# A two-layer transformer block on 8 cores: modulation columns on VectorE, layer 1's stacks by DMA, and another order of all steps

**Trace summary.** One profiled execution on the slowest core, in us unless ns is written; L12 is line 12 of the kernel. 1 busy time (PEld: TensorE's weight loads), 2 busy tenths in 40 slices (PEclk: granted clock), 3 DMA queues, 4 the chain that ended last, 5 costly groups with the idle time before them and its releaser, 6 DMA issues.

```text
span 276.7 us, 4908 instructions; the slowest of 8 cores (270.3 to 276.7 us)
## 1 busy us (share of the span) xinstructions
PE 243.1 (88%) x1803; PEld 159.1 (57%) x1803; DVE 167.3 (60%) x344; ACT 115.7 (42%) x234; POOL 81.3 (29%) x180
## 2 busy tenths in 40 slices
PE   0589899999997999998998988999999797874996
PEld 0645465353634545557864677786666575443884
DVE  2524994679767657665146898526677836488300
ACT  2024234445456647764522323544426644251431
POOL 4645111061322401631304753102012554502200
PEclk9999997799989999999999999999999959999799
DMA  6980995012004401180000012002330220000000
GB/s 149 266 251 0 125 257 208 1 49 71 3 1 139 167 0 41 13 314 0 1 2 0 0 47 69 0 2 75 109 86 5 66 93 2 0 0 2 0 19 19
DMA packets 12082, 18.36 MB, mean 66 GB/s; under 512 B 1623, under 2 KB 8987, under 8 KB 11803
## 3 DMA queue, kind: packets, MB, share of 16 engines
q1 hardware_dynamic: 12059, 18.06, 23.4%
HBM read 14.12 MB, written 0.26 MB: 52 GB/s over the span
## 4 chain that ended last, share of the span: by engine, by line
PE 66%; DVE 21%; issue 4%; DMA 4%; ACT 2%; POOL 1%; SPq 0%; DVEq 0%; ACTq 0%; POOLq 0%
PE PB L1086 23%; PE A L1086 14%; PE R L1086 12%; PE OA L1086 10%; DVE nmax L828 7%; DMA x<-in_x 2%; DMA qst<-mrow 2%; PE MI L1086 2%; DVE stat L744 2%; DVE tok L755 1%; DVE cmax L937 1%; DVE wide L938 1%; PE MI L1341 1%; DVE cqt L954 1%; DVE x L870 1%
## 5 line engine op out<-in xcount | busy, mean ns | idle before, releaser
L1033 ACT ACTIVATE ring<-A 128x512 f32<-128x512 f32 x96 | 52.1, 595 | 42.9 <-PE A L1086 33.7
L828 DVE TENSOR_REDUCE nmax<-R 128x1 f32<-128x512 f32 (+1 forms) x96 | 61.7, 684 | 10.8 <-PE R L1086 10.2
L1086 PE MATMUL R<-kst,qst 96*128 96x512 bf16 (+1 forms) x128 | 33.7, 336 | 3.3 <-DVE nmax L828 2.3
L1086 PE MATMUL A<-qst,kst 99*128 99x256 bf16 (+1 forms) x256 | 32.0, 255 | 2.4 <-DMA qst<-mrow 2.0
L647 POOL TENSOR_SCALAR mpart<-nmax 128x8 bf16<-128x8 f32 x16 | 3.2, 197 | 90.8 <-DVE nmax L828 55.9
L1086 PE MATMUL OA<-ring,vaug 128*32 128x256 f32 (+1 forms) x512 | 29.3, 347 | 0.0
L1086 PEld LDWEIGHTS A<-qst,kst 99*128 99x128 bf16 x256 | 18.8, 101 | 16.0 <-issue 4.5
L596 POOL TENSOR_SCALAR rstd<-mv 128x2 f32<-128x2 f32 (+1 forms) x12 | 2.4, 197 | 61.1 <-DVE mv L747 61.1
L1086 PEld LDWEIGHTS R<-kst,qst 96*128 96x128 bf16 x128 | 10.8, 98 | 16.3 <-DVE nmax L828 9.2
L1086 PEld LDWEIGHTS OA<-ring,vaug 128*32 128x32 f32 x512 | 13.7, 113 | 10.2 <-issue 5.8
L1068 ACT ACTIVATE wide<-wide 128x512 f32<-128x512 f32 x12 | 7.6, 631 | 16.7 <-DVE wide L938 16.7
(11 more groups left out here) (196 smaller groups left out, 448.6 us busy)
## 6 DMA issues: line engine op xcount, KB each, us to landing
w<-in_w SPq DMA_DIRECT2D x8, 512.0 KB, 5.7
ada_b<-in_ada_b SPq DMA_DIRECT2D x2, 1024.0 KB, 10.1
w_pqc<-in_pqc SPq DMA_DIRECT2D x2, 768.0 KB, 7.8
qst<-qpart SPq DMA_DIRECT2D x24, 64.0 KB, 2.6
rowv<-in_rowv SPq DMA_DIRECT2D x2, 640.0 KB, 7.6
kst<-kpart SPq DMA_DIRECT2D x18, 64.0 KB, 2.6
ada_a<-in_ada_a SPq DMA_DIRECT2D x2, 512.0 KB, 7.1
w_qk<-in_qk SPq DMA_DIRECT2D x2, 512.0 KB, 8.3
```

Of the source, the lines that this page charges most:

```text
L828: e.tensor_reduce(to, r, AX.X, ALU.max, negate=True).then_inc(s_max, 1)
L1033: e.activation(ring[:, m % RING, :], A[:, m % 2, :], ACT.Exp).then_inc(exp_done, 1)
L1086: return e.matmul(o, l, r, start=start, stop=stop, skip_group_check=True)
```

**Starting point.**

| | before |
|---|---|
| time, median of 3 runs (lowest to highest) | 277.25 us (275.4 to 278.2) |
| profiled execution: its own time / its span | 278.74 us / 276.7 us |
| spans of the eight cores | 270.3 to 276.7 us |
| busy share: PE, PEld, DVE, ACT, POOL | 88%, 57%, 60%, 42%, 29% |
| chain that ended last: PE, DVE, issue, DMA | 66%, 21%, 4%, 4% |
| moved by DMA | 18.36 MB |

**Task.**

```python
mod = silu(c) @ W_mod + b_mod
shift_a, scale_a, gate_a, shift_m, scale_m, gate_m = split(mod, 6)
q, k, v = heads((ln(x) * (1 + scale_a) + shift_a) @ W_qkv + b_qkv)
x = x + gate_a * (softmax(q @ k.T * HD ** -0.5) @ v @ W_proj + b_proj)
qc = ln(x) @ W_qc + b_qc
kc, vc = split(ctx @ W_kvc + b_kvc)            # layer 1: ln(ctx)
x = x + softmax(qc @ kc.T * HD ** -0.5) @ vc @ W_cproj + b_cproj
h = gelu((ln(x) * (1 + scale_m) + shift_m) @ W_mlp1 + b_mlp1)
x = x + gate_m * (h @ W_mlp2 + b_mlp2)
```

**Patch.** The shift and scale columns of the modulation come from VectorE: weights are stored transposed, and each of four operations for a block multiplies 128x256 weights by the broadcast silu(c) and sums along the row. The gates stay on TensorE, from a transfer of their own. The own half of layer 1's first query and key chunks goes to the stacks by DMA, and spreads 12 to 19, with their second set of 0/1 matrices, are gone. The matrices' memset stands at the start, and the whole of `STEPS` is in another order.

```diff
-          ("k", 4, "v"), ("q", 2, "s"), ("k", 5, "s"), ("k", 6, "v"), ("q", 3, "s"), ("k", 7, "s"),
-          ("k", 0, "v"), ("q", 0, "s"), ("k", 1, "v"), ("q", 1, "s"), ("k", 2, "v"), ("q", 2, "s"), ("k", 3, "v"), ("q", 3, "s"))
-SPREAD0 = 12
+          ("k", 4, "v"), ("q", 2, "s"), ("k", 5, "s"), ("k", 6, "v"), ("q", 3, "s"), ("k", 7, "s"))
...
-silu, stat1 0, load x 0, stat1 1, norm1 0, load cols 0, load const 0, load x 1, norm1 1, turn1 0, prep 0, sel 0,
-load mod_a 0, load qk 0, load v 0, load rows 0, load ones 0, load mod_b 0, load context 0, xt 0, turn1 1, xt 1, k 0,
-k_parts 0, q 0, q_parts 0, k 1, q 1, spread 0, spread 1, k_parts 1, v 0, load kv 0, spread 2, spread 3, rows 0 0,
...
-cross_turn 1 1 0, cross_turn 1 1 1, k 2, cross_av 1, k_parts 2, q 2, cross_norm 1 0, cross_norm 1 1, q_parts 4, k 3,
-k_parts 3, q 3, v 2, q_parts 5, spread 12, cross_proj 1, spread 13, spread 14, rows 8 0, spread 15, spread 16,
-q_stack 5, norm3 1, spread 17, spread 18, turn3 1, spread 19, rows 8 1, rows 8 2, fc1 1 0, rows 8 3, rows 9 0,
-fc1 1 1, rows 9 1, rows 9 2, fc1 1 2, max_row 8, fc1 1 3, fc1 1 4, fc1 1 5, fc1 1 6, fc1 1 7, fc2 1 0, scores 8 0,
...
+silu, stat1 0, norm1 0, stat1 1, norm1 1, load x 0, load cols 0, load const 0, load x 1, load mod_a 0, prep 0,
+turn1 0, turn1 1, load qk 0, xt 0, sel 0, xt 1, k 0, k_parts 0, q 0, q_parts 0, k 1, load v 0, q 1, spread 0,
+spread 1, k_parts 1, v 0, rows 0 0, load rows 0, spread 2, spread 3, q_parts 2, v 1, rows 0 1, load ones 0,
...
+turn2 1, fc1 0 6, cross_q 1, fc1 0 7, fc2 0 0, fc2 0 1, stat1 2, cross_rows 1 0 0, cross_rows 1 0 1,
+cross_rows 1 1 0, cross_rows 1 1 1, cross_turn 1 0 0, norm1 2, cross_turn 1 0 1, turn1 2, xt 2, cross_turn 1 1 0,
+cross_turn 1 1 1, k 2, k_parts 2, cross_av 1, cross_norm 1 0, k_stack 2, cross_norm 1 1, q 2, q_parts 4, k 3,
+k_parts 3, q_stack 4, k_stack 3, q 3, q_parts 5, cross_proj 1, rows 8 0, norm3 1, v 2, turn3 1, fc1 1 0, rows 8 1,
+fc1 1 1, rows 8 2, q_stack 5, rows 8 3, fc1 1 2, fc1 1 3, rows 9 0, rows 9 1, fc1 1 4, rows 9 2, max_row 8, rows 9 3,
...
+        silu_r = sb("silu_r", [P, D])
...
-        K_GATE = (None, 1, None, 5, 6, 7)
-        Q_GATE = (None, 2, 1, 3, None, 5)
+        K_GATE = (None, 1, 4, 5, 6, 7)
+        Q_GATE = (None, 2, 1, 3, 4, 5)
...
+                ld(e, silu_r, a["cond"].partition_broadcast(P), ld_cols)
...
-                    e.wait_ge(prep_full, PREP.index(("mod_a", 0)) + 1)
-                ld(e, ada_a, a[f"ada_a{i}"], ld_ada[2 * i])
+                    e.wait_ge(prep_ready, PREP.index(("mod_a", 0)) + 1)
+                ld(e, ada_a[:, 0:KC], a[f"ada_a{i}"][:, 0:KC], ld_ada[2 * i])
+                ld(e, ada_a[:, KC:], a[f"ada_a{i}"][:, KC:], ld_scale[i])
             elif what == "mod_b":
                 if i:
-                    e.wait_ge(prep_full, PREP.index(("mod_b", 0)) + 1)
+                    e.wait_ge(prep_ready, PREP.index(("mod_b", 0)) + 1)
                 ld(e, ada_b, a[f"ada_b{i}"], ld_ada[2 * i + 1])
+                ld(e, ada_g, a[f"ada_g{i}"], ld_ada[2 * i + 1])
...
-            def selection(i):
-
-                if i:
-                    e.wait_ge(av_done, products(A0))
-                else:
-                    e.wait_ge(ld_const, 16)
-                link(e.memset(ring.rearrange("p r n -> p (r n)")[:, 0:PARTS * HC * ROWS], 0.0))
+            def selection():
+
+                e.wait_ge(ld_const, 16)
...
+            link(e.memset(ring.rearrange("p r n -> p (r n)")[:, 0:PARTS * HC * ROWS], 0.0))
...
-                e.wait_ge(prep_full, k + 1)
+                if PREP_PE[k]:
+                    e.wait_ge(prep_full, sum(PREP_PE[:k + 1]))
                 if what == "mod_a" or what == "mod_b":
 
                     at = 0 if what == "mod_a" else 2
-                    names = (("shift_a", "scale_a"), ("shift_m", "scale_m"))[at // 2]
-                    e.tensor_tensor(modc[:, i, at, :], PB[:, 0, 0:KC], col(i, names[0], 0, KC), ALU.add)
-                    ins = e.scalar_tensor_tensor(modc[:, i, at + 1, :], PB[:, 0, KC:2 * KC], 1.0, col(i, names[1], 0, KC),
-                                                 ALU.add, ALU.add)
+                    w = (ada_a, ada_b)[at // 2]
+                    e.wait_ge(silu, 1)
                     if what == "mod_a":
                         e.tensor_scalar(colq[:, i, 0, :], col(i, "q", 0, KC), SCALE, None, ALU.mult)
-                        ins = e.tensor_scalar(colq[:, i, 1, :], col(i, "cq", 0, KC), SCALE, None, ALU.mult)
-                    else:
+                        e.tensor_scalar(colq[:, i, 1, :], col(i, "cq", 0, KC), SCALE, None, ALU.mult)
+                    e.wait_ge(ld_ada[2 * i + at // 2], 16 * (at // 2 + 1))
+                    for m in range(2 * KC):
+                        if what == "mod_a" and m == KC:
+                            e.wait_ge(ld_scale[i], 16)
+                        ins = e.scalar_tensor_tensor(w[:, m, :], w[:, m, :], 1.0, silu_r, ALU.mult, ALU.mult,
+                                                     accum_out=raw[:, at // 2, m:m + 1])
+                    link(ins)
+                    names = (("shift_a", "scale_a"), ("shift_m", "scale_m"))[at // 2]
+                    e.tensor_tensor(modc[:, i, at, :], raw[:, at // 2, 0:KC], col(i, names[0], 0, KC), ALU.add)
+                    ins = e.scalar_tensor_tensor(modc[:, i, at + 1, :], raw[:, at // 2, KC:], 1.0, col(i, names[1], 0, KC),
+                                                 ALU.add, ALU.add)
+                    if what == "mod_b":
...
+                    e.wait_ge(ld_cols, 32)
+                    e.activation(silu_r, silu_r, ACT.Silu).then_inc(silu, 1)
                     e.activation(silu_c, cols[:, 0:KC], ACT.Silu).then_inc(silu, 1)
...
-                    e.wait_ge(silu, 1)
-                    w = ada_a if what == "mod_a" else ada_b
-                    e.wait_ge(ld_ada[2 * i + (what == "mod_b")], 16)
-                    for j in range(2 * KC):
-                        for q in range(KC):
-                            ins = mm(PB[:, 0, j:j + 1], w[:, q, j * P:(j + 1) * P], silu_c[:, q:q + 1], q == 0, q == KC - 1)
-                    if what == "mod_b":
-
-                        for q in range(KC):
-                            ins = mm(PB[:, 1, :], silu_c[:, q:q + 1].broadcast_to([P, P]), w[:, q, 2 * D:], q == 0, q == KC - 1)
+                if what == "mod_b":
+                    e.wait_ge(silu, 2)
+                    e.wait_ge(ld_ada[2 * i + 1], 32)
+                    for q in range(KC):
+                        ins = mm(PB[:, 1, :], silu_c[:, q:q + 1].broadcast_to([P, P]), ada_g[:, q, :], q == 0, q == KC - 1)
...
-                if parity(g) == 0 and (chain(g) == 0 or A0 <= g < B0):
+                if parity(g) == 0 and chain(g) == 0:
...
-        shared[f"ada_a{i}"] = weight(np.concatenate([sh_a, sc_a], 1))
-        shared[f"ada_b{i}"] = weight(np.concatenate([sh_m, sc_m, g_a, g_m], 1))
+        shared[f"ada_a{i}"] = weight(np.concatenate([sh_a.T, sc_a.T], 0))
+        shared[f"ada_b{i}"] = weight(np.concatenate([sh_m.T, sc_m.T], 0))
+        shared[f"ada_g{i}"] = weight(np.concatenate([g_a, g_m], 1))
```

More of the change, by code:

```diff
@@ L155, in spread_for @@
 def spread_for(g, j):
-    if g < A0:
-        return (2, 3, 5, 6, 8, 9, 11, 12)[G * g + j]
-    return SPREAD0 + 2 * j + 2
+    return (2, 3, 5, 6, 8, 9, 11, 12)[G * g + j]
 def cross(c, t, k):
@@ L170 @@
 PREP_P = PREP.index(("mod_b", 1))
+PREP_PE = [what != "mod_a" for what, _ in PREP]
 STEPS = """
-silu, stat1 0, load x 0, stat1 1, norm1 0, load cols 0, load const 0, load x 1, norm1 1, turn1 0, prep 0, sel 0,
-load mod_a 0, load qk 0, load v 0, load rows 0, load ones 0, load mod_b 0, load context 0, xt 0, turn1 1, xt 1, k 0,
-k_parts 0, q 0, q_parts 0, k 1, q 1, spread 0, spread 1, k_parts 1, v 0, load kv 0, spread 2, spread 3, rows 0 0,
-k_stack 1, q_parts 2, spread 4, spread 5, rows 0 1, ident, rows 0 2, spread 6, spread 7, rows 0 3, spread 8,
@@ L192 @@
[L192 to L211, removed]
@@ L212 @@
-cross_turn 1 1 0, cross_turn 1 1 1, k 2, cross_av 1, k_parts 2, q 2, cross_norm 1 0, cross_norm 1 1, q_parts 4, k 3,
-k_parts 3, q 3, v 2, q_parts 5, spread 12, cross_proj 1, spread 13, spread 14, rows 8 0, spread 15, spread 16,
-q_stack 5, norm3 1, spread 17, spread 18, turn3 1, spread 19, rows 8 1, rows 8 2, fc1 1 0, rows 8 3, rows 9 0,
-fc1 1 1, rows 9 1, rows 9 2, fc1 1 2, max_row 8, fc1 1 3, fc1 1 4, fc1 1 5, fc1 1 6, fc1 1 7, fc2 1 0, scores 8 0,
-rows 9 3, rows 10 0, fc2 1 1, stat1 3, k_stack 3, max_row 9, scores 8 1, rows 10 1, rows 10 2, values 8 0,
@@ L217 @@
[L217 to L231, removed]
@@ L232 @@
-fc2 3 0
+silu, stat1 0, norm1 0, stat1 1, norm1 1, load x 0, load cols 0, load const 0, load x 1, load mod_a 0, prep 0,
+turn1 0, turn1 1, load qk 0, xt 0, sel 0, xt 1, k 0, k_parts 0, q 0, q_parts 0, k 1, load v 0, q 1, spread 0,
+spread 1, k_parts 1, v 0, rows 0 0, load rows 0, spread 2, spread 3, q_parts 2, v 1, rows 0 1, load ones 0,
```

(115 more changed lines are left out.)

**After the run.** The kernel now needs 2.8% more time.

The changed kernel takes 285.0 us (median of 4 runs, 283.5 to 285.9) against 276.6 us for the kernel before on the same chip (275.4 to 278.2): ratio 1.0284, 95% interval 1.0217 to 1.0351. It is slower; forecast were 269 us and a range that ended at 276. Every ratio compares only runs in the faster of two states that executions of any kernel fall into; medians are over all runs.

A forecast was written before the change was run, and what follows sets the result against it. TensorE was taken to bound the kernel, busy 88% of the span with 66% of the chain of waits. 277.25 - 1.5 - 1.5 - 1 - 4.5 = 268.75, so 269 us, range 261 to 276.

The forecast's parts named there:

- the sum itself: Whole kernel: 277.25 - 1.5 - 1.5 - 1 - 4.5 = 268.75, so 269 us.
- At the start: First modulation block: four VectorE passes, estimated 1.7 us plus two small additions, replace matmuls of 3.41 us; 1.5 us saved.
- The blocks that keep the gates on TensorE: Two blocks, 5.81 and 3.67 us of the chain: sixteen of twenty matmuls go, passes return; 1.5 and 1 us net.
- Into layer 1: Eight spreads, 6.6 us together, go with their copies; cross attention and the MLP move up; 4.5 us saved.
- issuing the twelve transfers: Into layer 1: twelve stack transfers take about 7.6 us on one queue, so first rows come no earlier than now.
- The strongest slower case: Sixteen passes delay maxima, stacks land late, saved TensorE time returns as waits: about 282 us; slower by over 1%: 0.13.
- its first reason: In the slower case, the sixteen VectorE passes, 6.7 us at 0.42 us each, all delay maxima.
- The late stacks: In the slower case, the stacks land late; no separate size given, about 282 us for the whole case.

**Why the prediction was wrong.**

The main cause: the change took dense matmul work out of places where TensorE then waited, and the new order sent one load too late. The step that failed is the sum itself: it counted TensorE's saved time at an unchanged clock, took the new order as free of new waits, and had no term for the clock behind a wait or for the late load, which decide the slowest core. The changed kernel takes 2.8% more than the kernel before (285.0 us). With sixteen useless matmuls (about 6.9 us of them) put into four of TensorE's waits it takes as long as the kernel before (278.2 us, ratio 0.9994); with only the second half of layer 0's w_2 (the second MLP weight) loaded earlier the ratio is 1.0037; with both it takes 274.25 us, 1.6% below the kernel before. These runs were made on several chips, each beside the kernel before, so the ratios count: the matmuls are worth 2.9 percentage points, the load 2.5, both together 4.5, more than the 2.8 that were lost. The filling also removes falls of the clock near 46 us that six cores of the kernel before have, so a part of its gain may be no undoing of the loss.

Point by point:

- **At the start 1.5 us were to be saved by four VectorE passes in place of sixteen narrow matmuls; time was lost.** The passes cannot begin before VectorE has normalized the second half of x. The changed kernel's core 3, 0 to 17 us (start, us, engine, line, operation):

```profile
10.21 0.84 DVE L753 TENSOR_SCALAR tok<-x,mv,rstd 128x256 f32<-128x256 f32 x2 [1.18 <-POOL rstd L598]
...
11.32 0.65 DVE L773 SCALAR_TENSOR_TENSOR ada_a<-ada_a,silu_r 128x256 f32<-128x256 f32 x1
...
14.09 0.57 ACT L1008 ACTIVATE xt<-R,modc 128x256 f32<-128x256 f32 x1 [7.34 <-DVE modc L778]
```

  The second normalization shrank from 2.51 us on every core before, where it ran beside GpSimd's memset, to 0.84 us. But the passes, 0.62 to 0.65 us each while GpSimd builds its matrices (0.42 us later on), stand behind it, where TensorE had worked beside it. From the start of that normalization to the first modulated columns it takes 3.9 us instead of 4.5, so 0.6 us are saved; but the normalization itself starts later, at 11.8 us instead of 9.6 (medians of the eight cores). The modulation on VectorE needs a broadcast transfer of the conditioning vector, which SyncE issues ahead of the second half of x; with the modulation back on TensorE, and this transfer gone, the normalization starts at 9.6 us again (this transfer alone was not taken out). In all the first modulated columns come at 15.7 us instead of 14.1.
- **The blocks that keep the gates on TensorE were to give 1.5 and 1 us.** On the quickest cores the stretch from the first exponential to the 17th went from 22.0 to 17.3 us, and the next 16 gave 2.9 us back: 1.8 us net, about as forecast. The medians of the eight cores went the other way, from 37.9 to 38.7 us for both together; with the filling matmuls every core takes 36.8 to 37.6 us. The second block gave nothing: the stretch from layer 1's last turned block to its last exponential took 34.7 us before (median) and 34.9 to 37.6 us after, longest on core 3, which waits 2.4 us there for a key stack, and on core 6, which has 10.2 us at half clock there; with the filling matmuls it takes 34.4 to 34.6 us.
- **Into layer 1, 4.5 us were forecast, from eight spreads (matmuls with 0/1 matrices, 0.82 us each) that DMA transfers replace.** It was right that issuing the twelve transfers would take about 7.6 us (7.9 us on the slowest core) and that the first rows would come no earlier on most cores. Wrong was that TensorE would meanwhile do other work: it stood 2.4 to 3.7 us for the query stack on all eight cores, and half-clock stretches followed on five of them. From layer 0's last exponential to layer 1's first maximum the quickest core gained 1.5 us (44.6 to 43.1), the median core 0.3 us, and the three cores with the late load lost 2 to 2.8 us. With the spreads back in place of the stacks, 6.6 us of matmuls more, the kernel was quicker: 1.1% above the kernel before instead of 2.8%.
- **The strongest slower case blamed the sixteen VectorE passes that replace the modulation matmuls.** The time it gave, 282 us, was near, and by luck in part, since its first reason does not hold: with the modulation back on TensorE the kernel is 2.7% above the kernel before, the same within the intervals. The late stacks that it also named did cost.

In the changed kernel's records TensorE's clock has the two levels of 2.4 and 1.2 GHz, and each us at the lower one went with 0.42 to 0.49 us more on a core. The Trainium skill, "TensorE: Matmul & The Clock Gate", section "HAM oscillation", tells of a matmul kernel whose waits for DMA bring the half clock back again and again, and counts the cost as half of the time at the lower level. By that rule the 17 us more of it on the slowest core (37.4 against 20.5 us) are an estimated 8.5 us. The runs here agree: 0.49 us for each us. What they add is that waits of 1.3 to 3.7 us among otherwise dense work were followed by it on some cores and not on others.

What stays open: how much of the filling's gain the kernel before could have had as well, and which part of the new order's other moves matters beside these two causes. With the old order, the modulation on VectorE and the stacks by DMA the kernel took 1.4% more than the kernel before, with a wait of 3.3 us for the query stack on its slowest core; filling that wait there was not tried.

**What to carry to other kernels.**

Work taken off the busiest engine is won only if the engine has other work for that place: follow what it will wait for next, and check the clock behind the wait. Read the slowest core beside the quickest one: an equal quickest core and a slower slowest one point to something that differs between cores, a clock or a late transfer, and not to the work. In a queue that carries both loads and transfers that wait for results, a load goes ahead of the transfer that waits, at a distance from its user, and not so early that it stands in front of another transfer on the path: with four weight loads moved back, so that they came to stand in front of transfers of maxima, and one stack moved forward, the kernel took 4.5% more than the kernel before instead of 2.8%, and TensorE waited 4.6 us for one transfer of maxima.

**What the runs showed of the hardware.**

More matmuls made the kernel faster: with sixteen useless ones in the waits the granted clock of the slowest core was 0.981 instead of 0.934, and the kernel was level with the one before instead of 2.8% slower. The fall is not the same on all cores of one run: in the changed kernel's profile core 3 had 10.3 us at half clock and core 6 had 37.4 us, with the same program. Placed behind the waits instead, the same matmuls went with nearly as high a clock (0.975 to 0.982 on the four slowest cores), so the idle times alone do not set it. In the profiles of the two kernels with the earlier load, cores 0 to 3 also show a third level, 0.81 of full speed, in stretches of 3.7 to 6.3 us; no run tells what brings it.
